# Graph attention with a residual layer norm: another order and other engines for the prologue

## The edit

- The row weights are made by eight matmuls with 128 columns (three of them useful), in two PSUM banks, and copied by two VectorE instructions.
- ScalarE, not VectorE, copies the second half of V, the first sum column of G, and the output constant.
- GpSimd multiplies fp by the fc bias, adds the heads up and adds the fp bias; TensorE sums over partitions with one matmul in place of eight.
- The loads of the matrices, of the first x and of the group's xT are issued behind the store of the first rows, not ahead of it.
- The transposes of the first group's columns come behind head 3 of graph 0, not behind head 2.

```diff
@@ sync
             sp.dma_start(xT_sb[0][:, 0, :], xT_v[:, 0, :]).then_inc(s_xT0, 16)
-            sp.dma_start(mats_sb[:], mats).then_inc(s_mats, 16)
-            sp.dma_start(x_in[0][:], x_v[0]).then_inc(s_x[0], 16)
-            sp.dma_start(xT_sb[0][:, 1:GROUP, :], xT_v[:, 1:GROUP, :]).then_inc(s_xT[0], 16)
             sp.wait_ge(s_min, 1)
             sp.dma_start(first_dram, first_rows[0:H, :]).then_inc(s_rst, 16)
             sp.wait_ge(s_rst, 16)
-            for part in range(2):
-                spread(0, part)
+            spread(0, 0)
+            sp.dma_start(xT_sb[0][:, 1:GROUP, :], xT_v[:, 1:GROUP, :]).then_inc(s_xT[0], 16)
+            spread(0, 1)
+            sp.dma_start(x_in[0][:], x_v[0]).then_inc(s_x[0], 16)
+            sp.dma_start(mats_sb[:], mats).then_inc(s_mats, 16)
             sp.dma_start(x_in[1][:], x_v[1]).then_inc(s_x[1], 16)
@@ gpsimd
             load_adj(0)
+            pool.wait_ge(s_fp[0], 16)
+            pool.wait_ge(s_fp[1], 16)
+            pool.tensor_tensor(bias_part[:], fp_sb[:], fcb_cols[:, 0:H].unsqueeze(2).broadcast_to([P, H, D]),
+                               ALU.mult).then_inc(s_bterm, 1)
+            for n, half in enumerate((HALF, HALF // 2, HALF // 4)):
+                pool.wait_ge(s_bterm, n + 1)
+                pool.tensor_tensor(bias_part[:, 0:half, :], bias_part[:, 0:half, :], bias_part[:, half:2 * half, :],
+                                   ALU.add).then_inc(s_bterm, 1)
+            pool.wait_ge(s_fpb, 16)
+            pool.wait_ge(s_bterm, 4)
+            pool.tensor_tensor(bias_part[:, 0, :], bias_part[:, 0, :], fpb_row[:], ALU.add).then_inc(s_bterm, 1)
             pool.wait_ge(s_v[0], 1)
@@ scalar
                 act.dma_start(fp_sb[:, heads, :], fp[:, heads, :]).then_inc(s_fp[n], 16)
+            act.dma_start(fpb_row[:], fpb).then_inc(s_fpb, 16)
...
             exp_rows(0)
+            act.wait_ge(s_v_ps, 2)
+            act.activation(V[:, HALF:H, :], ps_head[0][:, 1, :].rearrange("p (h d) -> p h d", h=HALF),
+                           ACT.Copy).then_inc(s_v[1], 1)
+            act.wait_ge(s_cols, 1)
+            act.activation(G[0][:, :, :, D], scaled(0)[1], ACT.Copy).then_inc(s_gcol0, 1)
             for u in range(1, NC):
                 copy_proj(0, u)
+            act.wait_ge(s_const_ps, 1)
+            act.activation(out_const[:], ps_head[1][:, 0, 0:D], ACT.Copy).then_inc(s_const, 1)
...
                             sum_x(1)
+                        if h == 3:
                             copy_cols(0)
@@ tensor
-                    m = pe.matmul(ps_proj[0][:, 3 * h:3 * h + 3], fcT_sb[:, h, :], qkk_w, start=True, stop=True)
+                    k = P * (h % HALF)
+                    m = pe.matmul(ps_proj[h // HALF][:, k:k + P], fcT_sb[:, h, :], qkk_wide, start=True, stop=True)
...
-                for h in range(H):
-                    m = pe.matmul(ps_head[1][:, 0, 0:D], fcb_cols[:, h:h + 1].broadcast_to([P, P]), fp_sb[:, h, :],
-                                  start=h == 0, stop=h == H - 1)
-                m.then_inc(s_const_ps, 1)
+                pe.wait_ge(s_bterm, 5)
+                pe.matmul(ps_head[1][:, 0, 0:D], ones[:].broadcast_to([P, P]), bias_part[:, 0, :],
+                          start=True, stop=True).then_inc(s_const_ps, 1)
...
-                        if h == 2:
+                        if h == 3:
                             columns(0)
@@ vector
-                dve.tensor_copy(w_rows[:, 0:B_ROW + H].rearrange("p (t h) -> p t h", t=3),
-                                ps_proj[0][:, 0:3 * H].rearrange("p (h t) -> p t h", t=3)).then_inc(s_wrows, 1)
+                for n in range(2):
+                    c = dve.tensor_copy(w_rows[:, 0:B_ROW + H].rearrange("p (t h) -> p t h", t=3)[:, :, HALF * n:HALF * (n + 1)],
+                                        ps_proj[n][:].rearrange("p (h t) -> p t h", h=HALF)[:, 0:3, :])
+                c.then_inc(s_wrows, 1)
...
-            dve.wait_ge(s_v_ps, 2)
-            dve.tensor_copy(V[:, HALF:H, :], ps_head[0][:, 1, :].rearrange("p (h d) -> p h d", h=HALF)).then_inc(s_v[1], 1)
             clamp_rows(0)
...
-            sum_column(0)
             copy_first_proj()
             for h in range(AHEAD):
                 weights(0, h)
-            dve.wait_ge(s_mats, 16)
-            dve.wait_ge(s_const_ps, 1)
-            dve.tensor_tensor(out_const[:], ps_head[1][:, 0, 0:D], fpb, ALU.add).then_inc(s_const, 1)
```

More of the change, by code:

```diff
@@ L11, with graph_attention_resnorm @@
 LOG_LIFT = 60 * math.log(2.0)
-def graph_attention_resnorm(nc, x, xT, adjT, fcT, fp, small, mats, out):
+def graph_attention_resnorm(nc, x, xT, adjT, fcT, fp, fpb, small, mats, out):
     F32 = mybir.dt.float32
@@ L54, in graph_attention_resnorm @@
         small_sb = sb("small", [P, P + 11 + 2 * LANE])
-        mats_sb = sb("mats", [P, 3, P])
-        fcb_cols = small_sb[:, 0:P]
-        qkk_w = small_sb[:, P:P + 3]
+        mats_sb = sb("mats", [P, 2, P])
+        fpb_row = sb("fpb_row", [P, D])
+        qkk_w = small_sb[:, 0:3]
+        qkk_wide = small_sb[:, 0:P]
+        fcb_cols = small_sb[:, 3:P + 3]
         qk_b = small_sb[:, P + 3:P + 5]
@@ L63, in graph_attention_resnorm @@
         pick_lane = small_sb[0:LANE, P + 11 + LANE:P + 11 + 2 * LANE]
-        warm = sb("warm", [P, 1])
-        ident, pick_max, fpb = (mats_sb[:, n, :] for n in range(3))
+        ones = sb("ones", [P, 1])
+        ident, pick_max = (mats_sb[:, n, :] for n in range(2))
         w_rows = sb("w_rows", [P, LANE])
@@ L71, in graph_attention_resnorm @@
         v_part = sb("v_part", [P, HALF, D])
+        bias_part = sb("bias_part", [P, H, D])
         v_sum = sb("v_sum", [P, D])
@@ L119, in graph_attention_resnorm @@
         s_fp = [sem(f"fp_w_loaded{n}") for n in range(2)]
+        s_fpb = sem("fp_bias_loaded")
         s_small = sem("small_constants_loaded")
@@ L128, in graph_attention_resnorm @@
         s_out = [sem(f"out_stored{n}") for n in range(2)]
-        s_warm = sem("warm_operand_ready")
+        s_warm = sem("ones_ready")
         s_set = sem("vector_setup_steps")
@@ L138, in graph_attention_resnorm @@
         s_vsum = sem("v_sum_steps")
+        s_bterm = sem("bias_terms_steps")
         s_const_ps = sem("out_const_in_psum")
@@ L160, in graph_attention_resnorm @@
         s_gcol = sem("sum_column_ready")
+        s_gcol0 = sem("first_sum_column_ready")
         s_xconst = sem("x_const_ready")
@@ L484, in warm_up @@
                 for _ in range(WARM):
-                    pe.matmul(ps_misc[:], warm[:].broadcast_to([P, P]), warm[:].broadcast_to([P, N]), start=True, stop=True)
+                    pe.matmul(ps_misc[:], ones[:].broadcast_to([P, P]), ones[:].broadcast_to([P, N]), start=True, stop=True)
             def row_weights():
@@ L491, in row_weights @@
                         pe.wait_ge(s_fc[h // HALF], 16)
-                    m = pe.matmul(ps_proj[0][:, 3 * h:3 * h + 3], fcT_sb[:, h, :], qkk_w, start=True, stop=True)
+                    k = P * (h % HALF)
+                    m = pe.matmul(ps_proj[h // HALF][:, k:k + P], fcT_sb[:, h, :], qkk_wide, start=True, stop=True)
                 m.then_inc(s_qk_ps, 1)
-                pe.matmul(ps_proj[1][:, 0:2], fcb_cols, qkk_w[:, 0:2], start=True, stop=True).then_inc(s_c_ps, 1)
+                pe.matmul(ps_misc[:, 0:2], fcb_cols, qkk_w[:, 0:2], start=True, stop=True).then_inc(s_c_ps, 1)
             def folded_weights(half):
@@ L532, in first_bias @@
                 pe.wait_ge(s_rmax, 1)
+                pe.wait_ge(s_shift0, 1)
                 pe.matmul(ps_misc[0:LANE, 0:1], pick_lane, row_max[0][0:LANE, :], start=True,
@@ L575, in proj @@
                         pe.wait_ge(s_wrows, 1)
-                    elif u == 1:
-                        pe.wait_ge(s_shift0, 1)
                 if n == 2:
@@ L593, in first_head_chunk @@
                     pe.wait_ge(s_v[1], 1)
-                    pe.wait_ge(s_gcol, 1)
+                    pe.wait_ge(s_gcol0, 1)
                     pe.wait_ge(s_proj_v, 1)
@@ L612, in head @@
                 if h == 0:
-                    pe.wait_ge(s_gcol, b + 1)
+                    pe.wait_ge(s_gcol, b)
                 if n == 1:
@@ L684, in row_weights @@
             def row_weights():
-                dve.memset(warm[:], 1.0).then_inc(s_warm, 1)
+                dve.memset(ones[:], 1.0).then_inc(s_warm, 1)
                 dve.memset(w_rows[:, B_ROW + H:LANE], 0.0)
                 dve.wait_ge(s_qk_ps, 1)
-                dve.tensor_copy(w_rows[:, 0:B_ROW + H].rearrange("p (t h) -> p t h", t=3),
-                                ps_proj[0][:, 0:3 * H].rearrange("p (h t) -> p t h", t=3)).then_inc(s_wrows, 1)
+                for n in range(2):
+                    c = dve.tensor_copy(w_rows[:, 0:B_ROW + H].rearrange("p (t h) -> p t h", t=3)[:, :, HALF * n:HALF * (n + 1)],
+                                        ps_proj[n][:].rearrange("p (h t) -> p t h", h=HALF)[:, 0:3, :])
+                c.then_inc(s_wrows, 1)
             def row_constant():
```

(15 more changed lines are left out.)

## What the kernel has to compute

```python
feat_proj = (feats @ fc_w + fc_b).reshape(bs, n, HEADS, dim).transpose(0, 2, 1, 3)
q = feat_proj @ q_w + q_b
k = feat_proj @ k_w + k_b
logits = q + jnp.swapaxes(k, -1, -2)
masked = logits + (1.0 - adj_mat[:, None]) * NEG
attn = softmax(leaky_relu(masked, negative_slope=0.01), axis=-1)
out = (attn @ feat_proj).transpose(0, 2, 1, 3).reshape(bs, n, HEADS * dim)
out = sigmoid(out @ fp_w + fp_b + feats)
x = layernorm(x + out)        # x (16, 512, 128), adj (16, 512, 512), all f32
```

## Baseline

| what | before |
| --- | --- |
| time, median of 3 runs | 607.32 us (607.09 to 607.41) |
| the profiled execution's own time | 606.89 us |
| its span | 605.1 us |
| TensorE (PE) busy | 594.8 us, 98% |
| VectorE (DVE) busy | 535.8 us, 89% |
| ScalarE (ACT) busy | 327.8 us, 54% |
| GpSimd (POOL) busy | 57.2 us, 9% |
| first head's first block on TensorE starts | 18.12 us |
| first head ends on TensorE | 25.46 us |
| V, second half, copied by VectorE (L822) | 13.65 us, for 0.69 us |
| v_part, 512 columns added by GpSimd (L309) | 1.29 us |
| one copy of a projection by ScalarE, four heads (L392) | 1.15 us |
| last landing of the first graph's spread rows seen by GpSimd | 23.5 us |

### One profiled run, no edit

How to read it: one execution, slowest core, us unless ns; L and a number is a source line. 1 busy time by engine, 2 the same in 40 slices (tenths; PEclk the granted TensorE clock), 3 DMA queues, 4 the chain that set the end, 5 groups by cost and what they waited for, 6 DMA issues and landing times.

```text
span 605.1 us, 12235 instructions
## 1 busy us (share of the span) xinstructions
PE 594.8 (98%) x4482; PEld 521.2 (86%) x4482; DVE 535.8 (89%) x1203; ACT 327.8 (54%) x1143; POOL 57.2 (9%) x64
## 2 busy tenths in 40 slices
PE   9999999999999999999999999999999999999994
PEld 5677988989898888989989888898989889898994
DVE  1986898998989899898989989899898989989696
ACT  1466456664655637756473655656555463655533
POOL 1300220020202002020010202002020100100001
PEclk9999999999999999999999999999999999999998
DMA  7737215135251423416135341412435042050001
GB/s 211 183 103 292 53 25 155 66 53 158 54 206 44 94 94 71 157 36 175 35 62 201 54 157 25 146 76 53 158 53 158 18 87 108 17 158 1 19 1 35
DMA packets 34059, 58.25 MB, mean 96 GB/s; under 512 B 1720, under 2 KB 26568, under 8 KB 31952
## 3 DMA queue, kind: packets, MB, share of 16 engines
q1 hardware_dynamic: 24672, 47.40, 23.4%
q0 software_dynamic: 8896, 9.45, 9.9%
q10 hardware_dynamic: 432, 0.63, 0.3%
HBM read 60.59 MB, written 5.27 MB: 109 GB/s over the span
## 4 chain that ended last, share of the span: by engine, by line
PE 96%; DVE 2%; ACT 1%; issue 1%; POOL 0%; POOLq 0%; DVEq 0%
PE ps_head L587 74%; PE ps_proj L582 18%; DVE W L750 1%; PE ps_misc L485 1%; PE ps_head L500 1%; PE ps_proj L492 1%; PE ps_rows L527 0%; ACT G L392 0%; PE ps_misc L557 0%; PE ps_rows L513 0%; PE ps_head L506 0%; DVE acc L779 0%; PE ps_misc L565 0%; DVE acc L888 0%; DVE acc L787 0%
## 5 line engine op out<-in xcount | busy, mean ns | idle before, releaser
L587 PEld LDWEIGHTS ps_head<-G,W 128*128 128x128 f32 x4096 | 468.3, 192 | 34.2 <-issue 33.8
L587 PE MATMUL ps_head<-G,W 128*128 128x129 f32 x4096 | 470.7, 275 | 0.0
L750 DVE SCALAR_TENSOR_TENSOR W<-C_bc,cols,adj 128x512 f32<-128x512 f32 x480 | 339.0, 768 | 0.0
L402 ACT ACTIVATE z<-ps_head,row_inv 128x128 f32<-128x128 f32 x508 | 145.3, 369 | 251.7 <-DVE row_inv L768 251.7
L392 ACT ACTIVATE G<-ps_proj,cols 128x128 f32<-128x128 f32 x480 | 131.1, 408 | 0.0
L582 PE MATMUL ps_proj<-V,xT 128*128 128x512 f32 x256 | 121.4, 595 | 0.0
L779 DVE TENSOR_TENSOR acc<-z,acc 128x512 f32<-128x512 f32 x111 | 75.9, 684 | 0.1
L582 PEld LDWEIGHTS ps_proj<-V,xT 128*128 128x128 f32 x256 | 43.5, 191 | 31.8 <-issue 30.7
L329 POOL TENSOR_TENSOR rstd<-var_eps,small 128x4 f32<-128x4 f32 x15 | 15.5, 1032 | 477.9 <-DVE var_eps L810 477.9
L765 DVE TENSOR_SCALAR row_sum<-ps_head 128x4 f32<-128x4 f32 x127 | 20.0, 157 | 41.5 <-PE ps_head L587 41.3
L768 DVE RECIPROCAL row_inv<-row_sum 128x4 f32<-128x4 f32 x127 | 22.6, 178 | 4.4
(11 more groups left out here) (79 smaller groups left out, 107.5 us busy)
## 6 DMA issues: line engine op xcount, KB each, us to landing
C_bc<-rows_dram SPq DMA_DIRECT2D x15, 1536.0 KB, 8.7
adj<-in_adjT POOLq DMA_DIRECT2D x16, 512.0 KB, 5.9
C_bc<-rows_dram SPq DMA_DIRECT2D x15, 512.0 KB, 5.4
x_in<-in_x SPq DMA_DIRECT2D x16, 256.0 KB, 2.7
out<-result SPq DMA_DIRECT2D x15, 256.0 KB, 2.5
xT<-in_xT SPq DMA_DIRECT2D x3, 1024.0 KB, 10.9
C_bc<-first_dram SPq DMA_DIRECT2D x1, 1024.0 KB, 6.6
rows_dram<-rows SPq DMA_DIRECT2D x4, 256.0 KB
```

The costliest lines, as they stand in the source:

```text
L402: a = act.activation(z[h % 2][:, ic, :], head_out(h, slice(0, D))[:, ic // 2, ic % 2, :], ACT.Copy, scale=row_inv[h % 2][:, ic:ic + 1])
L587: return pe.matmul(ps_head[n % 2][:, ic // 2, o:o + COLS], W[n % NP][:, jc, ic * P:(ic + 1) * P], G[(n // H) % 2][:, jc, n % H, :], start= ...
L750: dve.scalar_tensor_tensor(out=W[n % NP][:, jc, :], in0=C, scalar=t_cols[:, jc, h:h + 1], in1=adj[b % 3][:, jc, :], op0=ALU.max, op1=ALU.m ...
```

## Timing with the edit

The edit saved 0.66% of the run time.

The changed kernel takes 601.99 us (median of 6 executions, 601.47 to 602.71). The kernel before took 607.03 us beside it (median of 6, 604.94 to 607.41). The ratio is 0.9934, with a 95% interval of 0.9916 to 0.9951: about 4.0 us faster, 5.0 us by the medians. The two ways of counting differ because the kernel before has no single time.

| executions | time, us (mean granted clock) |
| --- | --- |
| before, early group, 3 of 29 | 603.6 (0.995) |
| before, middle group, 10 of 29 | 604.8 to 605.6 (0.992 to 0.994) |
| before, late group, 16 of 29 | 606.8 to 607.5 (0.996) |
| changed, all 6 | 601.5 to 602.7 (0.996 to 0.997) |

A forecast was written before the change was run, and what follows sets the result against it. After its start TensorE was taken to bound the kernel (594.8 us busy of 605.1). Clock 3.0, output constant 1.0 and columns 1.0 sum to 5.0 us, a little held back: 602.6 us, between 600.8 and 605.4.

The forecast's parts named there:

- the first term: Prologue up to the clamped rows: sooner clock rise through wide row weights, with folding and V copy, about 3.0 us sooner.
- The clock: TensorE's prologue: 1.0 us on row weights, 0.95 row pass, 0.9 and 0.4 later, less 0.2; about 3.0 us.
- soon after 5 us: Prologue: with 128 columns TensorE looks busy from 0.93 us, so 2.4 GHz was expected soon after 5 us.
- the row pass (forecast 0.95): Row pass in the prologue: at the upper clock level it should save 0.95 us.
- the first half of the folding (0.9): Folding in the prologue: its first half should save 0.9 us at the upper clock level.
- its second half and the V copy (0.4): Prologue: the folding's second half and the V copy leaving VectorE's chain should give 0.4 us.
- a second copy of the row weights: Prologue: the additional copy of the row weights should cost 0.2 us.
- The output constant: TensorE's queue: 1.78 us of records become one matmul of 0.25; waits for ScalarE's copies in head 0 leave 1.0 us.
- The transposes: First group's column transposes: behind head 3 the rows are long ready, removing 0.99 us of TensorE idle time; 1.0 us.
- The bias terms: GpSimd's bias terms: about 5.5 us, ending before 14 us, ahead of the matmul that needs them.
- held 0.3 us back: Off the 5.0 us sum: a little held back for the clock and for VectorE waiting on GpSimd.
- The other side: Prologue and head 0: low clock costs 0.6 us, late bias chain stalls TensorE some 3 us; 608.8 us; slower: 0.03.

## Review

### Why the prediction was right

**The main cause.** TensorE's clock rises sooner, and is not lost again, because the row weights are made with 128 columns instead of 3. Put alone into the kernel before, the wide matmuls gave 604.18 us against 606.87 (ratio 0.9977, 0.9961 to 0.9993); all ten executions lay between 603.57 and 604.64 us, below the middle group. Taken out of the changed kernel alone, they brought 605.07 us against 601.99, with a span 2.7 us longer and the row pass and the first half of the folding back at exactly their old 1.84 and 2.01 us. In the two profiles before and after, 2.5 of the 4.2 us are won ahead of the first transposes. That the clock can also be lost again is seen in one profile with narrow row weights, of the kernel before with the transposes moved: it had risen ahead of 5 us and fell at 7.6 us. The prediction named the wide matmuls and the sooner rise as the largest part, and said that the rest would come from the output constant and the transposes. What was off is the size of the first term, and the picture behind it of one fixed time.

**The clock, forecast at 3.0 us: measured 2.5.** The prediction had the clock rise "soon after 5 us". In the profiled execution of the changed kernel it rose at about 6.9 us, so that the row weights gained 0.4 us (3.21 to 2.84), not 1.0. The other parts were sized well: 0.8 us for the row pass (forecast 0.95), 0.9 us for the first half of the folding (0.9), 0.3 us for its second half and the V copy (0.4). The 0.2 us set down for a second copy of the row weights did not show: from the end of the row weights to the row pass it took 0.33 us, before 0.42. With the output constant put back, a profiled execution had the row weights in 1.99 us: the moment of the rise differs from one execution to the next. In the five profiled executions with wide row weights it lay just ahead of or at 5 us three times, as forecast, and at about 6.9 us twice. The prediction also read the kernel before from one execution and did not see that its time depends on that moment, from 603.6 to 607.5 us. The changed kernel stays within 1.2 us. This is also why the medians show 5.0 us and the ratio 4.0.
The Trainium skill, "TensorE: Matmul & The Clock Gate", section "What's actually happening", says that the slow clock is the default and activity releases it, and that the moment varies between runs because the monitor does not restart with the kernel. These traces agree: each starts its warm-up at the lower level (3.6 to 3.8 us for four records of 512 columns), and the moment of the rise varies. The page puts the variation at half a microsecond either way, measured on back-to-back matmuls; here the rises with wide row weights lie some 2 us apart (about 4.8 and 6.9 us, among kernels with the same prologue), and the measurement decides.

**The output constant, forecast at 1.0 us: measured 0.8 to 0.95.** Sixteen records of 0.11 us went from TensorE's queue, 1.78 us, and one matmul came. A part was lost to the wait for ScalarE's 1.15 us copy, as forecast. Between the first transposes and the end of head 0 the changed kernel needs 0.81 us less; with the matmuls put back, 0.95 us more.

**The transposes, forecast at 1.0 us: measured 1.2, less 0.36.** The idle time of 0.99 us went. But ScalarE now copies the columns behind head 3, at 41.06 us, 2.9 us after TensorE is done with head 3 and the transposes; before, this copy came 1.6 us ahead of the end of head 3. So ScalarE's copies of the next projections start late, at 42.15 us, TensorE waits 0.73 us for them ahead of one weight load, and the second pair of projections takes 2.07 us instead of 1.72. The prediction did not have this. Alone in the kernel before, the move was worth about 1.1 us in each group. In the changed kernel it is worth more: without it the median is 605.68 us, 3.7 us up. One reason is shown, a longer wait (1.54 us). The other, some 2.3 us in six of ten executions, stays open. A clock lost behind the wait would fit their mean granted clock (0.993 or 0.994) and the changed kernel with the transposes behind head 1, where a wait of 5.7 us did lose the clock, for 2.4 us. But no such execution was traced, and in the kernel before with wide row weights an execution with a mean of 0.993 took 604.38 us, no more than its neighbours. The parts therefore do not add up: undone one by one, the wide matmuls, the place of the transposes and the output constant cost 3.1, 3.7 and 0.75 us by the medians, together more than the whole gain.

**GpSimd and the loads.** The bias terms took 5.2 us (forecast 5.5) and were ready at 12.2 us, well ahead of the matmul at 18.26 us, as forecast ("before 14 us"). The prediction held 0.3 us back for the clock and for VectorE waiting on GpSimd. Those waits did not reach the end, though they were there: in the changed kernel the timeline of VectorE and GpSimd reads

```profile
22.55 5.11 DVE L778 SCALAR_TENSOR_TENSOR W<-C_bc,first_cols,adj 128x512 f32<-128x512 f32 x4
...
23.39 1.68 POOL L296 TENSOR_TENSOR x_const<-x_in,out_const 128x512 f32<-128x512 f32 x1
...
25.82 1.28 POOL L296 TENSOR_TENSOR x_const<-x_in,out_const 128x512 f32<-128x512 f32 x1
```

The four weight chunks of head 3 take 5.11 us, where undisturbed ones take 2.71 (3.95 in the kernel before, at the same place). The Trainium skill, "SBUF — State Buffer", section "SBUF: two separate sides", says that a VectorE instruction with two SBUF inputs and a GpSimd instruction that reads SBUF take one port pair in turns, each for a whole instruction. The longer time beside GpSimd's two additions agrees with it. The rows are clamped at 36.23 us, 1.3 us before TensorE comes to their transposes at 37.56, so in this place it costs nothing. Behind head 2 it would: there the first eight weight chunks behind head 0 took 3.72 + 3.51 us, where the kernel before took 3.95 + 2.73, and these 0.55 us are what the wait ahead of the transposes grew by, from 0.99 to 1.54 us. What the order of the loads is worth was not tried alone.

**The other side** (clock stays low, bias chain stalls TensorE, 608.8 us) did not come: no profiled execution with wide row weights had the low clock beyond 7.2 us in the prologue.

### What to carry to other kernels

Between a warm-up and the first real work, keep TensorE streaming columns: here matmuls of 3 columns left the clock low until 12 us, or it was lost behind them, and the row pass and the folding took nearly double (1.84 us against 1.05, 2.01 against 1.09). Before one reads a difference of a few microseconds, one should look at single executions, and at a trace from each group that they fall into; a kernel whose prologue hangs on the moment of the clock's rise has several times, as this one had, and a change may win by leaving only the best. Move work that waits on a slow side chain behind the next block of a busy engine, and then look for what that delays on the engine that consumes it.

### What the runs showed of the hardware

- The clock can fall while TensorE has hardly a gap: in the kernel before with the transposes moved, TensorE was busy 0.93 us of the microsecond from 6 to 7 us, mostly with 3-column matmuls, and then without a break in the row pass, and the granted clock fell at 7.6 us and was 0.50 from 8 to 11 us.
- At the lower clock level 128 columns cost no more than 3 here: a record with 3 columns took 0.20 us (3.21 us for 16), and up to 6.7 us both kernels show four records in each half microsecond, with a weight load of 128 columns for each. At the upper level eight records with 128 columns took 1.17 us, eight with 3 columns 1.07.
- The mean granted clock of an execution does not count the low clock ahead of the first rise: the late group, which is slowest, has 0.996, the middle one 0.993. It does count the end, where TensorE has no work left: the clock fell at about 597.3 us of 600.9 in the changed kernel (mean 0.997) and at about 595.4 us of 600.9 with the output constant put back (mean 0.995). So differences of 0.002 say nothing about the time.
